# Mamba scans of a four-layer block kernel: PE and ACT programs without loops, and one of 32 products with B moved to VectorE

### What is the reference?

```python
A = -jnp.exp(A_log)

def step(h, inp):
    xt, dtt, Bt, Ct = inp
    dA = jnp.exp(dtt[:, :, None] * A)
    h = dA * h + (dtt * xt)[:, :, None] * Bt[:, None, :]
    y = jnp.einsum('ben,bn->be', h, Ct)
    return (h, y)
h0 = jnp.zeros((Bsz, E, N), x.dtype)
xs = (xc.transpose(1, 0, 2), dt.transpose(1, 0, 2), Bm.transpose(1, 0, 2), Cm.transpose(1, 0, 2))
_, ys = jax.lax.scan(step, h0, xs)
y = ys.transpose(1, 0, 2) + xc * Dp
```

### What does the change do?

In each batch the product with B of step 19 is made by VectorE, between its scans 17 and 18, instead of by GpSimd; the counts that the engines and the DMA queue wait for are split accordingly. TensorE's and ScalarE's loops over batches are written out. VectorE's and GpSimd's loops stay.

```diff
@@ -3409,6 +3409,9 @@
     NS = SUNITS * NI
     NG, TALL, WIDE = 4, 32, 144
     LAG = NI + 1
+    by_vector = [l == 19 for l in range(NS)]
+    through_pool = [l + 1 - sum(by_vector[:l + 1]) for l in range(NS)]
+    through_vector = [sum(by_vector[:l + 1]) for l in range(NS)]
     nc = k.nc
     xc, sz = mem["xc"], mem["sz"]
     with Part(k) as p:
@@ -3443,7 +3446,11 @@
                     sp.dma_start(rows[0:SROWS, kh], mem["dt_rows"][:, 4 * kh:4 * kh + 4, tb * T:(tb + 1) * T]).then_inc(rows_in[kh], 16)
 
                 def next_dtx(n):
-                    sp.wait_ge(q["dbx"], n - 3)
+                    tb, l = (n - 4) // NS, (n - 4) % NS
+                    if by_vector[l]:
+                        sp.wait_ge(q["dbx_vector"], tb * through_vector[-1] + through_vector[l])
+                    else:
+                        sp.wait_ge(q["dbx"], tb * through_pool[-1] + through_pool[l])
                     load_dtx(mem, n, n // NS, channel(n // NI % SUNITS, n % NI))
 
                 load_rows(1)
@@ -3456,7 +3463,8 @@
                         load_mamba_weights(k, sp, mem, 2)
                         sp.wait_ge(weights_in, 224)
                 if m == 2:
-                    sp.wait_ge(q["dbx"], B * NS)
+                    sp.wait_ge(q["dbx"], B * through_pool[-1])
+                    sp.wait_ge(q["dbx_vector"], B * through_vector[-1])
                     sp.dma_start(k.X[:], mem["kept_x"]).then_inc(q["back"], 16)
                     sp.dma_start(k.H[:], mem["kept_h"]).then_inc(q["back"], 16)
                     sp.wait_ge(q["back"], 32)
@@ -3536,10 +3544,8 @@
 
                 pe.wait_ge(q["zeroed"], 1)
                 body(0, 0, True)
-                with pe.Fori(0, B // 2 - 1) as pair:
-                    body(2 * pair + 1, 1, False)
-                    body(2 * pair + 2, 0, False)
-                body(B - 1, 1, False)
+                for tb in range(1, B):
+                    body(tb, tb % 2, False)
                 for l in range(NS - LAG, NS):
                     chunk(B - 1, l)
                     if l in (NS - 6, NS - 5):
@@ -3607,10 +3613,8 @@
 
                 act.wait_ge(q["zeroed"], 1)
                 body(0, 0, True)
-                with act.Fori(0, B // 2 - 1) as pair:
-                    body(2 * pair + 1, 1, False)
-                    body(2 * pair + 2, 0, False)
-                body(B - 1, 1, False)
+                for tb in range(1, B):
+                    body(tb, tb % 2, False)
                 move(B - 1, 1, SUNITS - 2)
                 move(B - 1, 1, SUNITS - 1)
                 output(B - 1)
@@ -3631,7 +3635,8 @@
 
                 with pool.Fori(0, B) as tb:
                     for l in range(NS):
-                        times_b(tb, l)
+                        if not by_vector[l]:
+                            times_b(tb, l)
 
             @block.vector
             def _(dve):
@@ -3647,9 +3652,18 @@
                     if i == 0:
                         dve.wait_ge(q["chunked"], tb * NS + u * NI + NI)
                     dve.wait_ge(q["decayed"], 2 * n + 4)
-                    dve.wait_ge(q["dbx"], n + 1)
+                    if not by_vector[l]:
+                        dve.wait_ge(q["dbx"], tb * through_pool[-1] + through_pool[l])
+                    else:
+                        dve.wait_ge(q["dbx_vector"], tb * through_vector[-1] + through_vector[l])
                     v.tensor_tensor_scan(flat(h[:, u % 2, 4 * i:4 * i + 4, :]), decay[l % 2], dBx[l % 4], 0.0, ALU.mult,
                                          ALU.add).then_inc(q["scanned"], 1)
+
+                def times_b(tb, l):
+                    dve.wait_ge(dtx_in[l % 4], 32 * (tb * (NS // 4) + l // 4 + 1) + DTX)
+                    dve.wait_ge(q["scanned"], tb * NS + l + 1)
+                    v.tensor_tensor(per_step(dBx[l % 4]), per_step(kept[l % 4]), across(mem["B"][:, tokens(tb)], 4),
+                                    ALU.mult).then_inc(q["dbx_vector"], 1)
 
                 def gate(tb):
                     dve.wait_ge(q["y_ready"], tb + 3)
@@ -3661,6 +3675,8 @@
                 def body(tb, first):
                     for l in range(NS):
                         scan(tb, l)
+                        if l + 2 < NS and by_vector[l + 2]:
+                            times_b(tb, l + 2)
                         if l == 3 * NI + 2 and not first:
                             gate(tb - 1)
 
```

More of the change, by code:

```diff
@@ L3421, in mamba_scan @@
         gated = p.sb("gated", [P, SE, T])
-        names = ("zeroed", "cast", "decayed", "dbx", "scanned", "chunked", "built", "moved", "y_ready", "gated", "out", "y_read", "back", "spread_zeroed",
+        names = ("zeroed", "cast", "decayed", "dbx", "dbx_vector", "scanned", "chunked", "built", "moved", "y_ready", "gated", "out", "y_read", "back", "spread_zeroed",
                  "through_pool", "through_act")
```

### What did one profiled run look like?

One profiled execution on the slowest core, in us unless ns is written; L12 is line 12 of the kernel. 1 busy time (PEld: TensorE's weight loads), 2 busy tenths in 40 slices (PEclk: granted clock), 3 DMA queues, 4 the chain that ended last, 5 costly groups with the idle time before them and its releaser, 6 DMA issues. The chain is left out here.

```text
span 4406.7 us, 82280 instructions
## 1 busy us (share of the span) xinstructions
PE 3422.4 (78%) x26525; PEld 2224.7 (50%) x26525; DVE 3282.7 (74%) x5820; ACT 2366.2 (54%) x5461; POOL 2504.6 (57%) x2258
## 2 busy tenths in 40 slices
PE   5888888888866876875879799765877776777775
PEld 3666666666654654654744577421433342333343
DVE  4777777777746865765641688678999977999995
ACT  3555555555533533442332566565777756767771
POOL 2555555555534524423420233348999965999991
PEclk8999999999977977877989899877999997999996
DMA  1000000000000000000000000017777745777760
GB/s 55 9 9 9 9 9 9 9 9 9 9 20 0 0 6 15 0 6 5 0 27 0 20 1 1 15 57 240 233 233 233 233 139 171 233 229 234 230 219 33
DMA packets 196676, 328.22 MB, mean 74 GB/s; under 512 B 96048, under 2 KB 126016, under 8 KB 194368
## 3 DMA queue, kind: packets, MB, share of 16 engines
q1 hardware_dynamic: 196288, 323.29, 23.7%
HBM read 304.30 MB, written 18.87 MB: 73 GB/s over the span
## 5 line engine op out<-in xcount | busy, mean ns | idle before, releaser
L3562 ACT ACTIVATE banks<-banks,alog 128x255 f32<-128x255 f32 x2048 | 788.6, 448 | 338.1 <-DVE h L3651 221.2
L3629 POOL TENSOR_TENSOR dBx<-residual,b_by_state 128x1024 f32<-128x1024 f32 x256 | 597.2, 2354 | 23.4 <-POOLq L3622 16.6
L3651 DVE TENSOR_TENSOR_SCAN h<-banks,dBx 128x1024 f32<-128x1024 f32 x256 | 579.8, 2281 | 35.9 <-PE banks L3491 19.7
L3629 POOL TENSOR_TENSOR norm_featmajor<-norm,b_by_state 128x1024 f32<-128x1024 f32 x256 | 597.9, 2357 | 0.5 <-DMA norm<-mamba_dtx_rows 0.5
L3651 DVE TENSOR_TENSOR_SCAN h<-banks,norm_featmajor 128x1024 f32<-128x1024 f32 x256 | 581.0, 2282 | 6.2 <-POOL norm_featmajor L3629 0.5
L3476 PE MATMUL banks<-dt_rows,selectors 128*128 128x510 bf16 x1024 | 418.0, 409 | 156.8 <-ACT banks L3562 96.3
L3491 PE MATMUL banks<-h,c_spread 128*32 128x128 f32 x8192 | 345.0, 289 | 25.0 <-DVE h L3651 18.6
L3491 PEld LDWEIGHTS banks<-h,c_spread 128*32 128x32 f32 x8192 | 203.7, 113 | 201.8 <-issue 154.4
L3474 PE MATMUL banks<-dt_rows,selectors 128*128 128x255 bf16 x512 | 151.7, 296 | 138.8 <-ACT banks L3562 134.5
L973 POOL TENSOR_TENSOR weighted<-probs,f 128x1024 f32<-128x1024 f32 x64 | 120.8, 1904 | 215.3 <-DVE f L1024 214.2
L3476 PEld LDWEIGHTS banks<-dt_rows,selectors 128*128 128x128 bf16 x1024 | 110.0, 107 | 248.2 <-ACT banks L3562 169.4
(11 more groups left out here) (455 smaller groups left out, 8994.3 us busy)
## 6 DMA issues: line engine op xcount, KB each, us to landing
residual<-mamba_dtx_rows SPq DMA_DIRECT2D x512, 256.0 KB, 3.5
norm<-mamba_dtx_rows SPq DMA_DIRECT2D x512, 256.0 KB, 3.4
mamba_dt_rows<-dt_parts SPq DMA_DIRECT2D x8, 768.0 KB, 3.4
dt_rows<-mamba_dt_rows SPq DMA_DIRECT2D x32, 192.0 KB, 4.8
delta_blocks<-A_turned SPq DMA_DIRECT2D x256, 8.0 KB, 1.5
inv_turned<-delta_blocks SPq DMA_DIRECT2D x256, 8.0 KB, 1.8
mamba_dtx_rows<-dtx SPq DMA_DIRECT2D x16, 256.0 KB, 3.7
c_spread<-in_l3a_zero SPq DMA_DIRECT2D x2, 1160.0 KB, 6.4
```

The source lines that it names most:

```text
L3562: e = fn(per_step(decay[l % 2])[:, 2 * x + j, 1:], k.bank[x][:, j * T + 1:(j + 1) * T], ACT.Exp, scale=mem["A"][:, at:at + 1])
L3629: nc.gpsimd.tensor_tensor(per_step(dBx[l % 4]), per_step(kept[l % 4]), across(mem["B"][:, tokens(tb)], 4), ALU.mult).then_inc(q["dbx"], 1)
L3651: v.tensor_tensor_scan(flat(h[:, u % 2, 4 * i:4 * i + 4, :]), decay[l % 2], dBx[l % 4], 0.0, ALU.mult, ALU.add).then_inc(q["scanned"], 1)
```

### How fast was the old version?

| what | before |
|---|---|
| median of the runs | 4411.17 us |
| profiled execution, its time / its span | 4408.55 us / 4406.7 us |
| GpSimd, products with B (L3629), both scans | 512, of 2354 and 2357 ns mean |
| VectorE, scans (L3651), both scans | 512, of 2281 and 2282 ns mean |
| GpSimd idle before its products with B | 23.9 us, of it 16.6 us ahead of the first product of each scan, 3.6 us for VectorE, 3.7 us for DMA |
| VectorE idle before its scans | 42.1 us, of it 19.7 us for TensorE's contraction, 10.4 us for ScalarE, 3.7 us for GpSimd |
| first scan, starts of GpSimd's first and last pair of products | 2996.78 us and 3588.06 us |

### Did it help?

The kernel needs nearly the same time, 0.29% less.

| what | before | after |
|---|---|---|
| median of 18 runs each, same chips | 4404.65 us | 4395.77 us |
| ratio after / before | | 0.9971, 95% interval 0.9959 to 0.9984 |
| profiled execution, its time / its span | 4408.55 / 4406.7 us | 4389.23 / 4387.4 us |
| stage: start of the first scan to end of the last, both scans | 595.63 + 595.22 = 1190.85 us | 586.42 + 586.45 = 1172.87 us |
| GpSimd, start of its first product to end of its last, both | 1191.5 us | 1168.9 us |

The kernel became about 13 us faster (0.29% of 4405; 7 to 18 us by the interval of the ratio; the two medians lie 8.9 us apart), where 34 us were forecast. The traces show 18.0 us in the stage that the change touches.

The account below looks back on a forecast made before the run. GpSimd was taken to bound the scans at 74.1 us a batch; level with VectorE at about 71.9 us, 2.2 us in each of 16 batches gives 35 us. Less small waits, 4411 - 34 = 4377 us, between 4364 and 4400.

Parts of the forecast that it names:

- GpSimd bounds the scans at 2.315 us a step: In both scans GpSimd starts two products with B every 4.63 us and hardly waits; 74.1 us per 32-step batch.
- VectorE could go at 2.182 us: In the scans VectorE follows GpSimd but could be faster: 24 scans in 52.37 us behind a stall; 70.5 us a batch.
- VectorE's product costs 1.14 us of VectorE and nothing of GpSimd: One 128x1024 product per batch moves: GpSimd falls to 71.75 us, VectorE rises to 71.6 us, some 0.2 us more with ScalarE's copies.
- strongest way to the other side: In the scans, SBUF-reading products hold each other up and written-out programs still stall: about 4415 us; chance of slower 0.04.
- products of double length (18 us): VectorE's and GpSimd's products, both reading two SBUF operands at once, take twice as long: 18 us lost.
- stalls of the written-out programs: TensorE's and ScalarE's written-out programs stall on instructions as often as the loop: two 5 us stalls a scan, 20 us.
- the written-out programs end the stops: TensorE's loop stopped for 5.53 us; written out, no such stop, keeping 35 us and giving back at most 3.6 us.
- 3 or 4 us taken off for small waits between engines that are now level: In the scans, VectorE and GpSimd, level at about 71.9 us a batch, may wait on each other: 3 or 4 us.

### Why the prediction missed the size

The forecast was 4377 us, 34 us faster than the 4411 us it started from. Measured were 4395.77 us against 4404.65, and by the ratio of 0.9971 about 13 us. The direction held, but the gain was only a good third of the one forecast. The time lay inside the range given, 4364 to 4400 us, and part of that is luck: the kernel before came out 6.5 us below the 4411.

**The main cause of the measured outcome.** Of every batch's 2.3 us that GpSimd saves with one product less, about 1.0 us is given back at the same spot: GpSimd waits for the DMA of the next step's dt*x, which lost one product's time of lead, and what VectorE's product overlaps of GpSimd's next product is lost as well, since both read two operands from SBUF and, in these traces, only one of them gets on at a time. Over the 16 batches that was 10.5 us of waiting and 6.8 us of longer products, 17.3 us of the 37 us that 16 products cost. In the trace after, batches are 72.77 us apart; 74.05 before, 71.75 forecast. 16 x 1.28 = 20.5 us, of which the stage shows 18.0 and the runs 13. With both obstacles out (VectorE's product reading one operand from PSUM, the one load left out) the kernel took 0.9924 of before (0.9894 to 0.9954), 33.5 us less, with the stage 33.9 us shorter: the forecast size.

**That GpSimd bounds the scans at 2.315 us a step, and VectorE could go at 2.182 us: held.** With only TensorE's and ScalarE's loops written out, the time stayed (0.9994, 0.9976 to 1.0012); with both obstacles out a batch took 71.7 us, as long as 31 of GpSimd's products; and VectorE made scans at 2.18 us wherever it was behind.

**That VectorE's product costs 1.14 us of VectorE and nothing of GpSimd: the step that failed.** VectorE's product does take 1.14 us when it gets through, but as long as it runs, GpSimd's product stands, and the other way round: started together, at 4097 us of the trace after, they took 3.46 us on VectorE and 1.0 us more than usual on GpSimd. The prediction named this mechanism as its strongest way to the other side, but priced it as products of double length (18 us), reached the other side only together with stalls of the written-out programs, which did not come, and gave it little weight; the sum itself holds nothing for it. With the load of the next step left out and the SBUF operand kept, it was worse than that: VectorE's product took 4.54 us in the median, GpSimd stood 3.46 us in most batches for a free buffer, and the kernel ran at 1.0014 of before; with the operand in PSUM (and the wait for it) and all else equal, at 0.9924. The trace of the kernel before had shown it where nobody looks for it, ahead of the scans (timelines of GpSimd, then of VectorE, of the kernel before):

```profile
2965.59 1.17 POOL L3303 CAST dt_parts<-exp_minus_abs 128x1024 bf16<-128x1024 f32 x1 [2.86 <-DVE exp_minus_abs L3366]
2969.63 1.97 POOL L3303 CAST dt_parts<-exp_minus_abs 128x1024 bf16<-128x1024 f32 x1 [2.87 <-DVE exp_minus_abs L3366]
...
2969.48 1.22 DVE L3370 TENSOR_TENSOR dt_parts<-exp_minus_abs,dt_parts 128x1024 bf16<-128x1024 f32 x1
```

The same cast of GpSimd takes 1.17 us, and 1.97 us where VectorE has just begun a product of two SBUF operands. The Trainium skill, on the page "SBUF — State Buffer", section "Who interferes with whom", has this: an instruction of VectorE with two SBUF inputs contends with one of GpSimd that reads SBUF, the ports that they share are an exclusive lock, and the order of issue decides who blocks. The traces agree that one of the two stands; VectorE was held through more than one instruction, 3.42 us, where GpSimd's followed each other. That section also says that with at most one SBUF input, and outside of its two-port modes, VectorE does not contend; the product with a PSUM operand (1.20 us, with GpSimd's pair at 4.66 us beside it) agrees.

**The load of the next step: not in the prediction at all.** The buffers of dt*x are refilled when the product of four steps earlier is done. With one product gone from GpSimd's row, the refill for the following step has 4.63 us instead of 6.94, and mostly takes about 5. A refill at the usual pace would have landed in time: it is two transfers 0.64 us apart with a median of 3.5 us, 4.1 us together. But this one is slow before and after the change (its second transfer 4.0 to 5.5 and 3.7 to 5.6 us). Why it is slow stays open, and no run moved another step's product. With the exclusion removed and only this left, the kernel ran at 0.9936 and, again, 0.9950 of before, against 0.9924 with it gone too; the stages were 14.5 and 11.7 us longer. That rests on the traces: the intervals of these ratios overlap (0.9913 to 0.9959 and 0.9931 to 0.9968, against 0.9894 to 0.9954).

The two do not add: alone, the late load costs 12 to 15 us of stage and the exclusion 52 us (1208.54 against 1156.98), and together 15.9 us (1172.87 against 1156.98), because VectorE's product runs in the gap that the late load leaves. These are stages of one trace each.

**That the written-out programs end the stops and that the gain needs it: held.** The moved product alone, with the loops as before, gained nothing (1.0008, 0.9992 to 1.0024): TensorE's stops came through to GpSimd, which stood 13.4 us for VectorE instead of 3.6. The whole change has no such stop: VectorE never waits for TensorE's contraction inside its scans, where it waited 19.7 us before. The loops written out alone are worth 4.2 us of stage, and beside the moved product 20.7 us.

**3 or 4 us taken off for small waits between engines that are now level: about right.** VectorE, now nearly as loaded as GpSimd, ends the two scans 3.9 and 5.5 us behind GpSimd's last product, before 2.4 us each: so 4.6 us of the 22.6 by which GpSimd's own work became shorter do not reach the end.

What stays open is the difference between the traces and the runs: 18.0 us of stage against 13 us (7 to 18) in the ratio. The rest of the program moves by several us from one execution to the next, and one profiled execution of each kernel doesn't settle it.

### What carries over to other kernels?

Before an operation is moved from GpSimd to VectorE, look where its operands lie: with two of them in SBUF it is not beside GpSimd's work but in its row, and it may be held through several products of GpSimd's that follow each other without a gap; with one in PSUM it cost GpSimd's work nothing here. And when one piece drops out of an engine's row, look at what was timed by that row: a refill that follows the engine n pieces ahead then has one piece's time less to land, so look how long each of these refills takes, and not only at their median.

A stop that a ring of buffers hides is hidden only while the engine behind it has spare time; when that spare time is given to other work, remove the stop in the same change and judge the two together.

### What did the runs show of the hardware that was not expected?

- VectorE's blocked product did not always get in after the GpSimd product that it had met. At 4097 us it waited for one, and GpSimd's next one was held; at 3195.47 us of the run without the load for step 20 it waited for the rest of one and all of the next, 3.4 us in all, until GpSimd's row had a gap.
- Leaving out the load that GpSimd, the engine that bounds the stage, waited for made the stage 35.7 us longer.
- Loads of one size from one queue are not equally fast: the second transfer of a load of dt*x took 3.5 us in the median, and 4.0 to 5.5 us for step 20 of each batch before the change.
- The same code ahead of the scans took between 2983.84 and 3005.92 us up to the first product in eight profiled executions, 22 us apart, more than the change is worth.
